# Causal attention: the diagonal mask moved from TensorE matmuls to a VectorE add-and-max and a GpSimd select

## The chip, the cores and the metric

The kernel runs on one core of a Trainium2 chip. The metric is the device time of one execution in microseconds. Three runs of the kernel before took 887.12, 888.29 and 894.76 us; the median, 888.29 us, is the time before.

## What is computed

Two transformer layers over x of 4 x 512 x 128. The change is in the first part, causal attention with 16 heads of 8:

```python
scores = jnp.einsum('bhid,bhjd->bhij', Q, K) / scale
QJ = jnp.einsum('bhid,hde->bhie', jnp.tanh(Q), J_attn)
delta = jnp.einsum('bhie,bhje->bhij', QJ, jnp.tanh(K))
scores = scores + lambda_attn * delta
causal = jnp.triu(jnp.ones((S, S), dtype=bool), k=1)
scores = jnp.where(causal, -jnp.inf, scores)
probs = jax.nn.softmax(scores, axis=-1)
out = jnp.einsum('bhij,bhjd->bhid', probs, V)
```

It stands between a layer norm and a residual add. Behind it come a routed feed-forward layer, a state-space layer and a second routed feed-forward layer, each with its layer norm and residual.

## The kernel before

The four stages run one after the other, each in a block of its own, with hand-written semaphores. Attention takes about the first 262 us.

Queries and keys, with their tanh features, are split into three bf16 parts each and stacked in QA and KA (96 rows), so that one bf16 matmul gives scores in full precision. Three more rows hold the negated row maxima, so that the score matmul subtracts them. Heads go in groups of four: four batch elements times four groups make 16 groups q.

The loops of all engines run over steps t = -2 to 17 and units u = 0 to 9 of a step. A step t does four things at once:

- **Scores of group t**, ten units (`scores_unit`, L601). Scores are computed transposed (keys on partitions) and only for the causal blocks, so a unit is 512 columns of PSUM, in one of two buffers `st`. ScalarE takes the exponential of each unit into `probs` (`exponential`, L468). Every key tile j has one diagonal block, its first 128 columns, half of which must be masked. `scores_t` (L593) does this with a second matmul (L599): identity times `mask_k`, which adds -1e30 in PSUM ahead of the exponential.
- **Row maxima of group t + 2**, eight units (`maximum_unit`, L617): two heads times 1, 2, 3 or 4 key tiles of 128 columns, into one of two buffers `mx`. Here too a second matmul for each head (L627) adds the mask `mask_q` to the diagonal block. VectorE reduces both heads of a unit in one instruction (`maximum`, L338, the reduction is L342). PE may write a buffer again when `mx_read` says that it is read. After units 0 and 1 VectorE splits the maxima of group t + 1 into three bf16 parts (`maximum_parts`, L345, first instruction L351); PE turns them at unit 3, and ScalarE sends them into the stacks with a DMA.
- **Value products of group t - 1** (`probs_values`, L561) ahead of unit 2, fp32, once all ten exponentials are done. PE's order puts them between scores and maxima of unit 1 and those of unit 2. ScalarE copies the result, PE turns it at unit 7 (L576), VectorE divides by the denominator after its fifth maximum (`outputs`, L358).
- **Work on other batch elements**: projections of queries (u = 1), keys (u = 5) and J (u = 9) in the last step of each four, values in the next; the output projection (L586, heads turned at u = 0, projected at u = 5) in steps 5, 9, 13 and at the end. The splitting into parts is shared: VectorE makes the bf16 casts (`first_part` L327, `second_part` L334), GpSimd the remainders (`rest_of` L233, `last_part` L237). GpSimd has a plain queue, L286 to L291: for each batch element and feature, wait, remainder, wait, last part. SP spreads the parts with DMAs.

GpSimd has nothing else to do in attention after its start (memsets, a few DMA issues for the first batch element).

Of the kernel before, what the change touches and what calls it, by code (L numbers as in the profile page):

```python
# [12 lines left out]
ALU = mybir.AluOpType  # L13
# [34 lines left out]
FIRST_BF16 = (("ident_b", P), ("mask_q", P), ("mask_k", P))  # L48
# [72 lines left out]
def attention(nc, x_sb, A, packs, C):  # L121
# [7 lines left out]
    with ExitStack() as ctx:  # L129
# [7 lines left out]
        mask_q, mask_k = C["mask_q"], C["mask_k"]  # L137
# [9 lines left out]
        V = sb("V", [P, 2, TT, H, HP])  # L147
        row_max = sb("row_max", [P, 2, TT, GROUP])
# [21 lines left out]
        max_rows = [sem("max_rows0"), sem("max_rows1")]  # L170
        st_psum, exp_done, pv_psum, ot_ready = sem("st_psum"), sem("exp_done"), sem("pv_psum"), sem("ot_ready")
# [4 lines left out]
        ST_UNITS, MX_UNITS = 10, 8  # L176
        SPREADS = 4 * len(Q_ORDER)
# [55 lines left out]
        def rest_of(eng, x):  # L233

            return eng.tensor_tensor(rest[:, x, :], feat[:, x, :], parts[:, x, 0, :], ALU.subtract)  # L235
# [36 lines left out]
        @block.gpsimd  # L272
        def _(pool):

            nc.gpsimd.memset(V[:], 0.0).then_inc(padded, 1)
            pool.wait_ge(padded, 1)
            nc.gpsimd.memset(V[:, :, :, :, HD:HD + 1], 1.0).then_inc(padded, 1)
            pool.wait_ge(padded, 2)

            nc.gpsimd.memset(KA[ROWS:ROWS + 3, :, :, :].bitcast(F32), TWO_ONES).then_inc(padded, 1)  # L280
            pool.wait_ge(padded, 3)
            for x in range(4):
                pool.wait_ge(hi_ready, x + 1)
                for blk in pool_blocks(x):
                    spread(nc.gpsimd, stacked_pool, 0, x, blk)
            for b in range(1, B):  # L286
                for x in range(4):
                    pool.wait_ge(hi_ready, 4 * b + x + 1)
                    rest_of(nc.gpsimd, x).then_inc(rest_ready, 1)
                    pool.wait_ge(mid_ready, 4 * b + x + 1)  # L290
                    last_part(nc.gpsimd, x).then_inc(lo_ready, 1)  # L291

        @block.vector
        def _(dve):
# [43 lines left out]
            def maximum(q, i):  # L338
                p, r = divmod(i, TT)
                m = MX_UNITS * q + i  # L340
                dve.wait_ge(mx_psum, m + 1)
                nc.vector.reduce_max(row_max[:, q % 2, r, 2 * p:2 * p + 2], mx[:, m % 2, :, 0:P * (r + 1)],  # L342
                                     AX_X).then_inc(mx_read, 1)

            def maximum_parts(q):  # L345

                dve.wait_ge(mx_read, MX_UNITS * (q + 1))
# [167 lines left out]
        def _(pe):  # L515
# [45 lines left out]
            def probs_values(q):  # L561

                b, g = divmod(q, NG)
                pe.wait_ge(exp_done, ST_UNITS * (q + 1))
# [28 lines left out]
            def scores_t(out, q, a, j):  # L593

                b, g = divmod(q, NG)
                h = GROUP * g + a
                mm(out, KA[0:ROWS + 3, b % 2, h, j * P:(j + 1) * P], QA[0:ROWS + 3, b % 2, h, j * P:S],  # L597
                   start=True, stop=False)
                return mm(out[:, 0:P], ident_b[:], mask_k[:], start=False, stop=True)  # L599
# [17 lines left out]
            def maximum_unit(q, i):  # L617
# [3 lines left out]
                if m >= 2:  # L621
                    pe.wait_ge(mx_read, m - 1)
                for a in range(2):
                    h = GROUP * g + 2 * p + a
                    mm(mx[:, m % 2, a, 0:P * (r + 1)], QA[0:ROWS, b % 2, h, tiles[r]],  # L625
                       KA[0:ROWS, b % 2, h, 0:P * (r + 1)], start=True, stop=False)
                    last = mm(mx[:, m % 2, a, tiles[r]], ident_b[:], mask_q[:], start=False, stop=True)  # L627
# [885 lines left out]
def host_arrays(inputs):  # L1513
# [22 lines left out]
    c["ident_b"], c["mask_q"], c["mask_k"] = np.eye(P), mask, mask.T  # L1536
# [46 lines left out]
```

## Time and profile before

| | us |
|---|---|
| median of three runs | 888.29 |
| lowest, highest | 887.12, 894.76 |
| profiled execution, own time | 892.41 |
| its span, first to last instruction | 890.6 |

The profile shows one execution. Busy time of an engine is the time in which it ran an instruction; matmuls overlap in the pipeline, so two durations in a row can add up to more than the time between their starts. A row of a timeline gives the start in us from the span's start, the duration (of all that are merged into the row, from the first start to the last end), the engine, the line of the kernel and the operation with its output and inputs, how many are merged (xN), and in brackets how long the engine was idle before it and what ended that. Rows of groups give the count, the busy sum in us, the mean duration in ns and the idle time ahead of them.

### The profile page before, as it was taken

The numbers are of one execution on the slowest core, as the hardware profiler recorded it, in microseconds if no ns is written. First come the engines' busy times: TensorE is split into PE (matmuls) and PEld (weight loads), VectorE is DVE, ScalarE is ACT, GpSimd is POOL, SyncE is SP. The second block draws the span as 40 slices with busy tenths as digits, with TensorE's granted clock in tenths as the row PEclk, the third lists the DMA queues.
The fourth block names the chain that finished last, engine by engine and source line by source line (L and its number), as shares of the span: only waits on it lengthen the run. The fifth ranks groups of instructions, "written<-read, shape, count | busy, mean of one in ns | idle before, by whom it ended". The sixth has DMA issues, their size and how long they took to land. (4 is left out here: it accounts for less than half of the span.)

```text
span 890.6 us, 11121 instructions
## 1 busy us (share of the span) xinstructions
PE 619.6 (70%) x3677; PEld 379.4 (43%) x3677; DVE 641.8 (72%) x926; ACT 385.5 (43%) x726; POOL 436.9 (49%) x239
## 2 busy tenths in 40 slices
PE   3389999999965788346764875686566664788881
PEld 0245565555535677212221321232222234677771
DVE  7477766866326554489999999999999977544443
ACT  3035656646531333284652655366444321333332
POOL 6121120400000577148956885697599900577771
PEclk9999999999985799667986999699789875799997
DMA  3612030400007112100000000000000015111115
GB/s 100 198 56 89 22 124 2 135 11 3 2 1 261 31 47 47 60 0 0 0 1 0 0 1 0 0 1 1 0 0 0 1 45 215 30 48 47 48 44 156
DMA packets 34524, 40.67 MB, mean 46 GB/s; under 512 B 3888, under 2 KB 29808, under 8 KB 34352
## 3 DMA queue, kind: packets, MB, share of 16 engines
q1 hardware_dynamic: 29632, 30.74, 10.4%
q0 software_dynamic: 4608, 9.19, 3.8%
q8 instruction: 23, 0.38, 0.2%
q10 hardware_dynamic: 240, 0.20, 0.1%
q14 instruction: 21, 0.17, 0.1%
HBM read 20.12 MB, written 7.21 MB: 31 GB/s over the span
## 5 line engine op out<-in xcount | busy, mean ns | idle before, releaser
L1312 POOL TENSOR_TENSOR m_inflow<-m_dx,m_b_all 128x1024 f32<-128x1024 f32 x64 | 237.1, 3733 | 26.1 <-ACT m_b_all L1408 25.8
L1497 PE MATMUL m_out<-m_seen,pack_later_f 128*128 128x512 f32 x256 | 152.1, 725 | 92.9 <-DVE m_seen L1260 92.9
L1271 DVE TENSOR_TENSOR_SCAN m_state<-m_decay,m_inflow 128x1024 f32<-128x1024 f32 x64 | 197.3, 3084 | 4.3 <-POOL m_inflow L1312 4.3
L978 POOL DMA_INDIRECT f_xs<-f_tokens,f_token x62 | 65.7, 1059 | 189.4 <-DVE f_token L859 171.1
L342 DVE TENSOR_REDUCE a_row_max<-a_mx 128x2 f32<-128x256 f32 (+3 forms) x128 | 102.6, 821 | 50.5 <-PE a_mx L627 50.0
L482 ACT ACTIVATE a_probs<-a_st 128x512 f32<-128x512 f32 x160 | 91.8, 596 | 80.3 <-PE a_st L599 78.1
L1497 PEld LDWEIGHTS m_out<-m_seen,pack_later_f 128*128 128x128 f32 x256 | 51.9, 221 | 169.9 <-DVE m_seen L1260 129.0
L1408 ACT COPY m_b_all<-m_b 128x512 f32<-128x512 f32 x64 | 37.3, 583 | 129.1 <-PE m_b L1457 100.2
L1412 ACT ACTIVATE m_decay<-m_rate,m_a_neg 128x511 f32<-128x511 f32 x128 | 85.4, 717 | 0.8 <-DVE m_state L1271 0.7
L992 POOL DMA_INDIRECT f_pair_y<-f_y,f_pair x62 | 69.9, 1127 | 29.8 <-ACT f_y L950 16.6
L889 DVE TENSOR_TENSOR f_hid<-f_sg,f_p_u 128x384 f32<-128x384 f32 x62 | 34.4, 554 | 68.1 <-PE f_p_u L1055 68.1
L625 PE MATMUL a_mx<-a_KA,a_QA 96*128 96x128 bf16 (+3 forms) x256 | 70.9, 330 | 17.0 <-DMA a_QA<-a_parts 13.4
L1260 DVE TENSOR_TENSOR m_seen<-m_state,m_c 128x1024 f32<-128x1024 f32 x64 | 76.6, 1197 | 0.0
L597 PE MATMUL a_st<-a_QA,a_KA 99*128 99x512 bf16 (+3 forms) x256 | 67.6, 309 | 7.4 <-ACT a_probs L482 7.1
L882 DVE COPY f_w_now<-f_w_all 128x1152 f32 x62 | 48.6, 784 | 23.9 <-issue 18.7
L235 POOL TENSOR_TENSOR a_rest<-a_feat,a_parts 128x512 f32<-128x512 f32 x12 | 14.4, 1201 | 101.0 <-DVE a_parts L332 101.0
L627 PE MATMUL a_mx<-pack_first_bf 128*128 128x128 bf16 x256 | 55.8, 236 | 0.0
L1055 PE MATMUL f_p_g<-f_xsT,f_w_now 128*128 128x128 f32 x372 | 55.5, 288 | 0.0
L1064 PE MATMUL f_p_y<-f_w_now,f_hid 128*128 128x128 f32 x372 | 52.6, 278 | 0.9 <-ACT f_y L950 0.9
L1055 PE MATMUL f_p_u<-f_xsT,f_w_now 128*128 128x128 f32 x372 | 53.2, 281 | 0.0
L1055 PEld LDWEIGHTS f_p_g<-f_xsT,f_w_now 128*128 128x128 f32 x372 | 49.0, 201 | 0.6
L1457 PE MATMUL m_b<-m_bc,pack_later_bf 96*128 96x512 bf16 x64 | 28.4, 444 | 28.9 <-ACT m_b_all L1408 26.0
(198 smaller groups left out, 1042.1 us busy)
## 6 DMA issues: line engine op xcount, KB each, us to landing
f_w_all<-in_f_w SPq DMA_DIRECT2D x16, 576.0 KB, 7.5
a_QA<-a_parts SPq DMA_DIRECT2D x44, 128.0 KB
a_KA<-a_parts SPq DMA_DIRECT2D x44, 128.0 KB
f_back<-f_pair_y SPq DMA_DIRECT2D x12, 256.0 KB, 4.0
f_tokens<-f_xn SPq DMA_DIRECT2D x8, 256.0 KB, 2.3
pack_later_bf<-in_later_bf SPq DMA_DIRECT2D x1, 1056.0 KB, 8.7
x_sb<-in_x SPq DMA_DIRECT2D x4, 256.0 KB, 4.7
out<-x_sb SPq DMA_DIRECT2D x4, 256.0 KB, 2.5
```

The costliest lines, as they stand in the source:

```text
L342: nc.vector.reduce_max(row_max[:, q % 2, r, 2 * p:2 * p + 2], mx[:, m % 2, :, 0:P * (r + 1)], AX_X).then_inc(mx_read, 1)
L482: nc.scalar.activation(dst, src, ACT.Exp).then_inc(exp_done, 1)
L597: mm(out, KA[0:ROWS + 3, b % 2, h, j * P:(j + 1) * P], QA[0:ROWS + 3, b % 2, h, j * P:S], start=True, stop=False)
L625: mm(mx[:, m % 2, a, 0:P * (r + 1)], QA[0:ROWS, b % 2, h, tiles[r]], KA[0:ROWS, b % 2, h, 0:P * (r + 1)], start=True, stop=False)
L978: nc.gpsimd.indirect_dma_start(xs[:, s % RING, :], None, tokens, bass.IndirectOffsetOnAxis(ap=token[:, s:s + 1], axis=0)).then_inc(xs_in[s ...
L992: nc.gpsimd.indirect_dma_start(pair_y, bass.IndirectOffsetOnAxis(ap=pair[:, s:s + 1], axis=0), y[:, s % RING, :], None).then_inc(y_out[s % ...
L1055: last = mm(to[:, k, c:c + P], w_now[:, r, w0 + c:w0 + c + P], xsT[:, k, :], start=True, stop=True)
L1260: nc.vector.tensor_tensor(seen[:, k, :, :], state[:, i % 3, :, :], p_c[:, k, :].rearrange("p (o t) -> p o t", o=1) .broadcast_to([P, HALVE ...
L1271: nc.vector.tensor_tensor_scan(state[:, i % 3, :, :].rearrange("p h t -> p (h t)"), decay[:, i % AHEAD, :, :].rearrange("p h t -> p (h t)" ...
L1312: nc.gpsimd.tensor_tensor(inflow[:, k, :, :], dx[:, b % 2, :, :], b_all[:, k, :] .rearrange("p (o t) -> p o t", o=1) .broadcast_to([P, HAL ...
L1412: last = nc.scalar.activation(decay[:, k, half, 1:], rate[:, b % 2, half, 1:], ACT.Exp, scale=a_neg[:, half, n:n + 1])
L1497: last = mm(p_out[:, b % 2, :], w_out[:, half, :], seen[:, k, half, :], start=False, stop=(n == DS - 1 and half == HALVES - 1))
```

## The change

The mask matmuls go, at both places. In their stead:

- The maxima are taken by VectorE with an instruction that adds a mask and keeps the running maximum: `tensor_tensor_reduce`, which adds one row of `mask_wide` (bf16, 384 zeros and then the 128-column mask, cut so that the mask falls on the last block) to the scores in PSUM, writes the sums into an unused tile `junk`, and gives the maximum of one head. It takes one head at a time, so a unit needs two instructions, and `mx_read` counts two for a unit. A further wait guards `junk`.
- The scores go into the exponential unmasked. GpSimd then sets the masked half of each diagonal block of `probs` to zero, in place, with `affine_select`: eight instructions a group, each on two blocks of 128 columns. Units 1, 2, 3, 4 and 6, 7, 8, 9 of the exponentials are followed by one each.
- The value products wait for the eight selects as well.
- GpSimd's queue is laid out anew: it follows the steps and units, selects first and the remainders of the next batch element at given units.

```diff
-FIRST_BF16 = (("ident_b", P), ("mask_q", P), ("mask_k", P))
+FIRST_BF16 = (("ident_b", P), ("mask_wide", S))
...
+        junk = sb("junk", [P, 2, 2, S], BF16)
...
+        MASK_AFTER = {1: (0, 0), 2: (0, 1), 3: (0, 2), 4: (0, 3), 6: (1, 0), 7: (1, 1), 8: (1, 2), 9: (1, 3)}
+        MASKS = len(MASK_AFTER)
...
-            for b in range(1, B):
-                for x in range(4):
-                    pool.wait_ge(hi_ready, 4 * b + x + 1)
-                    rest_of(nc.gpsimd, x).then_inc(rest_ready, 1)
-                    pool.wait_ge(mid_ready, 4 * b + x + 1)
-                    last_part(nc.gpsimd, x).then_inc(lo_ready, 1)
+            def rests(b, x):
+                pool.wait_ge(hi_ready, 4 * b + x + 1)
+                rest_of(nc.gpsimd, x).then_inc(rest_ready, 1)
+
+            def lasts(b, x):
+                pool.wait_ge(mid_ready, 4 * b + x + 1)
+                last_part(nc.gpsimd, x).then_inc(lo_ready, 1)
+
+            def mask(q, u):
...
+                p, part = MASK_AFTER[u]
+                pool.wait_ge(exp_done, ST_UNITS * q + u + 1)
+                pair = probs[:, q % 2, 2 * p:2 * p + 2, :]
+                if part in (0, 3):
+                    first = 0 if part == 0 else 2 * S
+                    blocks = pair[:, :, first:first + P]
+                else:
+                    blocks = pair[:, part - 1, S:2 * S].rearrange("p (n c) -> p n c", c=P)[:, 0:TT:TT - 1, :]
+                nc.gpsimd.affine_select(out=blocks, in_=blocks, pattern=[[0, 2], [1, P]], compare_op=ALU.is_ge, fill=0.0,
+                                        base=0, channel_multiplier=-1).then_inc(masked, 1)
+
+            a_side = {6: [(rests, 0)], 9: [(rests, 1), (lasts, 0)]}
+            b_side = {1: [(rests, 2), (lasts, 1)], 3: [(rests, 3)], 4: [(lasts, 2)], 8: [(lasts, 3)]}
+            for t in range(FIRST, LAST + 1):
+                b = (t + 1) // NG + 1
+                for u in range(ST_UNITS):
+                    if 0 <= t < NQ and u in MASK_AFTER:
+                        mask(t, u)
+                    for first, side in ((-1, a_side), (0, b_side)):
+                        if b < B and t >= first and t % NG == first % NG:
+                            for job, x in side.get(u, ()):
+                                job(b, x)
...
             def maximum(q, i):
                 p, r = divmod(i, TT)
                 m = MX_UNITS * q + i
+                n = P * (r + 1)
                 dve.wait_ge(mx_psum, m + 1)
-                nc.vector.reduce_max(row_max[:, q % 2, r, 2 * p:2 * p + 2], mx[:, m % 2, :, 0:P * (r + 1)],
-                                     AX_X).then_inc(mx_read, 1)
+                if m >= 2:
+                    dve.wait_ge(mx_read, 2 * (m - 1))
+                for a in range(2):
+                    nc.vector.tensor_tensor_reduce(out=junk[:, m % 2, a, 0:n], in0=mx[:, m % 2, a, 0:n],
+                                                   in1=mask_wide[:, S - n:S], scale=1.0, scalar=-3e38,
+                                                   op0=ALU.add, op1=ALU.max,
+                                                   accum_out=row_max[:, q % 2, r, 2 * p + a:2 * p + a + 1]
+                                                   ).then_inc(mx_read, 1)
...
             def probs_values(q):
 
                 b, g = divmod(q, NG)
+                pe.wait_ge(masked, MASKS * (q + 1))
                 pe.wait_ge(exp_done, ST_UNITS * (q + 1))
...
-                mm(out, KA[0:ROWS + 3, b % 2, h, j * P:(j + 1) * P], QA[0:ROWS + 3, b % 2, h, j * P:S],
-                   start=True, stop=False)
-                return mm(out[:, 0:P], ident_b[:], mask_k[:], start=False, stop=True)
+                return mm(out, KA[0:ROWS + 3, b % 2, h, j * P:(j + 1) * P], QA[0:ROWS + 3, b % 2, h, j * P:S],
+                          start=True, stop=True)
...
                 if m >= 2:
-                    pe.wait_ge(mx_read, m - 1)
+                    pe.wait_ge(mx_read, 2 * (m - 1))
                 for a in range(2):
                     h = GROUP * g + 2 * p + a
-                    mm(mx[:, m % 2, a, 0:P * (r + 1)], QA[0:ROWS, b % 2, h, tiles[r]],
-                       KA[0:ROWS, b % 2, h, 0:P * (r + 1)], start=True, stop=False)
-                    last = mm(mx[:, m % 2, a, tiles[r]], ident_b[:], mask_q[:], start=False, stop=True)
+                    last = mm(mx[:, m % 2, a, 0:P * (r + 1)], QA[0:ROWS, b % 2, h, tiles[r]],
+                              KA[0:ROWS, b % 2, h, 0:P * (r + 1)], start=True, stop=True)
```

## Rows read from the trace of the kernel before

**Rows 1.** The page, busy time of each engine over the span.
```profile
PE 619.6 (70%) x3677; PEld 379.4 (43%) x3677; DVE 641.8 (72%) x926; ACT 385.5 (43%) x726; POOL 436.9 (49%) x239
```

**Rows 2.** Windows: stretch, length, busy PE PEld DVE ACT POOL, clock, DMA share, GB/s.
```profile
200.00:220.00 20.00, 18.62 (x203) 11.98 (x196) 14.06 (x27) 12.45 (x24) 0.00 (x0) 1.00 0.01 3
240.00:260.00 20.00, 14.52 (x134) 7.80 (x134) 1.65 (x6) 10.55 (x20) 0.00 (x0) 0.99 0.01 1
```

**Rows 3.** PE's timeline in a plain step.
```profile
191.59 0.22 PE L599 MATMUL a_st<-pack_first_bf 128*128 128x128 bf16 x1
191.65 0.22 PE L597 MATMUL a_st<-a_QA,a_KA 99*128 99x128 bf16 x1
...
193.81 0.28 PE L625 MATMUL a_mx<-a_KA,a_QA 96*128 96x256 bf16 x1 [0.47 <-DVE a_row_max L342]
...
198.71 2.36 PE L569 MATMUL a_pv<-a_probs,a_V 128*32 128x512 f32 x32
201.00 0.34 PE L597 MATMUL a_st<-a_QA,a_KA 99*128 99x384 bf16 x1
```

**Rows 4.** VectorE's timeline, the same plain step.
```profile
188.63 0.16 DVE L351 TENSOR_SCALAR a_max_rest<-a_row_max 128x16 f32<-128x16 f32 x1
...
195.52 0.26 DVE L365 RECIPROCAL a_den<-a_misc 128x16 f32<-128x16 f32 x1 [0.48 <-PE a_misc L576]
...
196.02 2.60 DVE L342 TENSOR_REDUCE a_row_max<-a_mx 128x2 f32<-128x768 f32 x3
...
199.42 0.17 DVE L351 TENSOR_SCALAR a_max_rest<-a_row_max 128x16 f32<-128x16 f32 x1
...
202.00 0.96 DVE L342 TENSOR_REDUCE a_row_max<-a_mx 128x2 f32<-128x768 f32 x1 [1.57 <-PE a_mx L627]
203.31 1.56 DVE L342 TENSOR_REDUCE a_row_max<-a_mx 128x2 f32<-128x1024 f32 x2 [0.36 <-PE a_mx L627]
```

**Rows 5.** VectorE's timeline, the marks of other kinds of steps.
```profile
96.93 0.17 DVE L351 TENSOR_SCALAR a_max_rest<-a_row_max 128x16 f32<-128x16 f32 x1
...
110.03 0.53 DVE L351 TENSOR_SCALAR a_max_rest<-a_row_max 128x16 f32<-128x16 f32 x1
...
121.42 0.16 DVE L351 TENSOR_SCALAR a_max_rest<-a_row_max 128x16 f32<-128x16 f32 x1
...
173.34 0.17 DVE L351 TENSOR_SCALAR a_max_rest<-a_row_max 128x16 f32<-128x16 f32 x1
```

**Rows 6.** Groups by form, the row maxima's largest and smallest.
```profile
L342 DVE TENSOR_REDUCE a_row_max<-a_mx 128x2 f32<-128x1024 f32 x32 | 39.1, 1221 | 6.3 <-PE a_mx L627 6.1
...
L342 DVE TENSOR_REDUCE a_row_max<-a_mx 128x2 f32<-128x256 f32 x32 | 13.4, 419 | 12.1 <-PE a_mx L627 11.8
```

**Rows 7.** VectorE's timeline, twelve of its smallest instructions back to back.
```profile
14.79 0.87 DVE L102 BATCH_NORM_AGGREGATE a_mv<-a_stats 128x2 f32<-128x6 f32 x12
```

**Rows 8.** GpSimd: two memsets in its timeline, and the remainder's group by form.
```profile
0.75 3.51 POOL L275 MEMSET a_V<- 128x4096 f32 x1 [0.29 <-POOLq L1572]
4.32 0.31 POOL L277 MEMSET a_V<- 128x128 f32 x1
...
L235 POOL TENSOR_TENSOR a_rest<-a_feat,a_parts 128x512 f32<-128x512 f32 x12 | 14.4, 1201 | 101.0 <-DVE a_parts L332 101.0
```

**Rows 9.** Timelines of VectorE and GpSimd where a cast and a remainder meet.
```profile
103.76 0.42 DVE L332 CAST a_parts<-a_feat 128x512 bf16<-128x512 f32 x1
...
108.23 1.27 DVE L332 CAST a_parts<-a_feat 128x512 bf16<-128x512 f32 x1
...
108.06 1.16 POOL L239 TENSOR_TENSOR a_parts<-a_rest,a_parts 128x512 bf16<-128x512 f32 x1 [2.65 <-DVE a_parts L336]
```

**Rows 10.** The page, group of the scan in the state-space stage.
```profile
L1271 DVE TENSOR_TENSOR_SCAN m_state<-m_decay,m_inflow 128x1024 f32<-128x1024 f32 x64 | 197.3, 3084 | 4.3 <-POOL m_inflow L1312 4.3
```

**Rows 11.** VectorE's timeline at the start, and the constant pack's DMA issue (KB, us to landing).
```profile
5.45 6.81 DVE L304 TENSOR_SCALAR a_xn<-x_sb,a_mv,a_rstd 128x128 f32<-128x128 f32 x4
...
pack_first_bf<-in_first_bf SPq DMA_DIRECT2D x1, 96.0 KB, 4.1
```

More of the change, by code:

```diff
@@ L135, in attention @@
         ident, ident_b, bq, bk, lam, bv, bo = (C[n] for n in ("ident", "ident_b", "bq", "bk", "lam", "bv", "bo"))
-        mask_q, mask_k = C["mask_q"], C["mask_k"]
+        mask_wide = C["mask_wide"]
         bqs = sb("bqs", [P, 1])
@@ L170, in attention @@
         max_rows = [sem("max_rows0"), sem("max_rows1")]
+        masked = sem("masked")
         st_psum, exp_done, pv_psum, ot_ready = sem("st_psum"), sem("exp_done"), sem("pv_psum"), sem("ot_ready")
@@ L340, in maximum @@
                 m = MX_UNITS * q + i
+                n = P * (r + 1)
                 dve.wait_ge(mx_psum, m + 1)
-                nc.vector.reduce_max(row_max[:, q % 2, r, 2 * p:2 * p + 2], mx[:, m % 2, :, 0:P * (r + 1)],
-                                     AX_X).then_inc(mx_read, 1)
+                if m >= 2:
[6 more added lines that the diff above has]
+                                                   ).then_inc(mx_read, 1)
             def maximum_parts(q):
-                dve.wait_ge(mx_read, MX_UNITS * (q + 1))
+                dve.wait_ge(mx_read, 2 * MX_UNITS * (q + 1))
                 if q >= 2:
@@ L1535, in host_arrays @@
     mask = np.where(after, -1e30, 0.0)
-    c["ident_b"], c["mask_q"], c["mask_k"] = np.eye(P), mask, mask.T
+    c["ident_b"], c["mask_wide"] = np.eye(P), np.concatenate([np.zeros((P, S - P)), mask], axis=1)
     for tag, names in (("f0", ("router_w", "gate_w", "up_w", "down_w")),
```

## Prediction

> **What bounds the kernel now.** I read the page first. PE is busy for 620 us of the 890.6 us span, VectorE for 642 us, and no engine is full over the whole [rows 1]. So the question is what binds in the stage that is changed, and that is the first 262 us. The table of windows says it: in a window of pure attention PE is busy for 18.62 of 20 us, VectorE for 14.06, ScalarE for 12.45 and GpSimd not at all [rows 2]. PE is the limit there. The other three stages are not touched, and they start when attention ends, so what attention gains or loses is the kernel's.
>
> The matmul durations overlap, so a busy sum does not give the price of a matmul; the starts do. In PE's timeline a mask matmul starts at 191.59 and the next matmul at 191.65: a slot of 58 ns at the 2.4 GHz level [rows 3]. The reader is to see a gap there as well: at 193.81 PE has waited 0.47 us for a row maximum. PE is the limit, but only just.
>
> The work goes in steps, one per group of four heads. In VectorE's timeline the first instruction after the eighth pair of a step (line 351) marks its length: 188.63 to 199.42, 10.79 us [rows 4]. There are 18 steps (t = -2 to 15): six plain ones of 10.7 to 12.1 us; three with the output projection (173.34 to 188.63, 15.29 us [rows 4, 5]); two that begin a new batch element's features (96.93 to 110.03, 13.1 us) and three that finish them (110.03 to 121.42, 11.39 us [rows 5]); two before the first scores; and two at the end without maxima.
>
> **What goes.** 512 mask matmuls, 32 a step. At 58 ns a step loses 1.86 us of PE work, 29.7 us in all. If PE stayed the limit everywhere, the kernel would take 859 us. It does not stay the limit.
>
> **What VectorE gets.** Eight reductions over two heads a step become sixteen add-and-max instructions over one head each. Columns stay: 5120 a step. Between the 1024-column and the 256-column reductions lie 802 ns for 768 columns, 1.044 ns a column, and a fixed part of 152 ns in the duration [rows 6]. Back to back part of that overlaps: the pair at 203.31 takes 1.56 us with 0.42 for its second, which so starts 1.14 us after the first: 1.07 us of columns and 0.07 us of fixed slot [rows 4, 6]. The new instruction is not in the trace. It streams one operand from PSUM and one from SBUF, writes a tile, and gives a one-column result too. Its column price I take as the reduction's, which also carries a running maximum.
>
> Its fixed slot, f, decides the case. The low end is the reduction's own 0.07 us. The high end is that nothing overlaps and the second result costs a fixed part of its own: twice 152 ns, 0.30 us [rows 6]. I take 0.14 us: the reduction's slot and that of one tiny instruction, since twelve of them in a run of 0.87 us are 67 ns apart [rows 7]. It is nearest to these two rows because the operation has two results, a stream and a column.
>
> The Trainium skill, "VectorE: DVE Perf Modes", section "Two Vector instructions with no wait between them", counts an operation that also writes out its accumulator as two instructions. No run here shows it yet; by that rule the low end could not be had, and the gain of the first rival below would be gone.
>
> **A plain step.** With less on PE, the loop that limits runs through both engines. PE may fill the maxima buffer of unit u only after VectorE has read unit u-2, and the 2.3 us of value products (198.71 to 201.00 [rows 3]) stand between units 1 and 2. So the loop is: VectorE finishes unit 7; PE does unit 1 of the next step, the value products, scores and unit 2; VectorE does units 2 to 7. Today the first leg runs from 198.1 (196.02 + 0.87 + 1.14 + 0.07) to 202.00, 3.9 us [rows 4]; six mask slots lie in it, so it becomes 3.55. The second leg has 4352 columns (4.54 us), twelve fixed slots, 0.5 us of output scaling, and about 0.3 us of the present 0.48 us wait for the transposed outputs: 5.34 + 12f. A step is then 8.89 + 12f: 10.57 us at f = 0.14, against 10.79. PE's own work would be 8.9 us at most, and ScalarE is busy for 12.45 of 20 us, 6.7 us a step [rows 2]; neither limits. Break-even is f = 0.158. Six steps: -1.3 us.
>
> **The other steps**, each at f = 0.14. Output projection: 3.3 us of PE work stands between units 4 and 5, and only units 5 to 7 count behind it; masks save 0.9 us, six slots of (0.14 - 0.07) give 0.4 back: -0.5 each, -1.5. New features begun: PE has some 2.8 us more, so it saves about 1 us and 12 slots take 0.8 back: -0.2 each, -0.4. Features finished: VectorE is the limit there already, with gaps of about 1.2 us in 11.4. It gets 16f - 8 x 0.07 = 1.68 us, of which the gaps take 0.5: +1.2 each, +3.5. First two steps (maxima alone): +1.68 less 16 mask slots at 107 ns, half of them hidden: +0.8 each, +1.6. Last two: ScalarE and PE take turns, half of the 0.93 us saved counts: -0.5 each, -1.0. Sum +0.9 us.
>
> **What GpSimd gets.** Eight selects a step over 128 x 256 elements, in place. The low end of one is a memset: 3511 - 311 ns for 3968 elements is 0.81 ns each, and 0.2 us fixed: 0.41 us. The high end is the two-input operation, 1201 ns for 512: 0.6 to 0.8 us for 256 [rows 8]. I take 0.5, nearer to the memset, as one operand is read. That is 4 us a step on an engine that is idle in plain steps; in a step that finishes features it has five of its 1.16 us operations too, 9.8 us of 12.6. They cover each other only if nothing before them waits long: its queue now has the selects between the remainders, so a late VectorE cast holds the next select, and PE's value products behind that. The last select starts when exponential 9 is done, about 197.9; the value products start at 198.71, so 0.5 us and two semaphore hops fit. If VectorE limits, this cover stays, and I cost the wait at nothing; without it, 0.2 us a step.
>
> The selects have a second price. At 108.23 a cast on VectorE that takes 0.42 us elsewhere took 1.27 us, while a GpSimd operation ran from 108.06 to 109.22 [rows 9]. In plain steps the small casts of the maxima lie under the value products. In the three steps that finish features, five casts each lose about 0.1 us (busy share 0.38 times a mean rest of 0.25): +1.5 us. The Trainium skill's "SBUF — State Buffer", section "Who interferes with whom", says that a VectorE copy in a two-port mode and GpSimd lock each other out for a whole instruction, and it speaks against this change; the trace agrees, with 1.27 against 0.42 us.
>
> The constant pack grows from 96 to 160 KB at the start. VectorE is in its first normalisation until 12.26 us, and the pack, issued in the first 3 us, lands 4.1 us later [rows 11]: 5 us of cover. The new wait of VectorE on itself asks for the unit before last and is met.
>
> **Sum.** +0.9 + 1.5 = +2.4 us. The profiled execution took 892.41 us around its span of 890.6, 4.1 above the median of 888.29; a difference does not depend on that, so 888.3 + 2.4 = 890.7 us. Each 0.01 us of f is worth 194 slots, 1.9 us. About 1% (8.9 us) is what a measurement of this kernel can tell from no change.
>
> **Rivals.** (1) The new instruction costs no more than the reduction, f = 0.07: plain -6.4, projection -2.7, begun -2.0, finished 0, first -0.4, last -1.0, casts +1.5: -11 us, 877. For it: both are single instructions on the same columns. Against: the second result. (2) The other side: VectorE becomes the limit. At f = 0.30 the sum is +34, 922 us; at 0.22, +18, 906; it is slower by 1% from f = 0.17. For it: VectorE is nearly full in the steps that finish features, and gates PE for 0.47 us of a plain step now. Against: nothing overlapping at all is worse than any neighbour here. (3) The selects cost 1.0 us: GpSimd needs 13.8 us in three steps of 12.6 (+3.6), the value products wait 0.5 us sixteen times (+8), casts lose twice as much: +15, 904. The Trainium skill's lock-out rule works this way too, since a select that waits behind a cast is late for PE. (4) The running maximum goes at the scan's rate, 3084 ns for 1024 columns [rows 10]: three times the columns' price, over 150 us lost. The reduction's rate speaks against it.
>
> **Chances.** Forecast (f 0.10 to 0.18, selects hidden) 0.42; rival 1 0.23; rival 2 0.23; rival 3 0.10; rival 4 0.02. Rival 1 with its edge gives faster 0.24; the forecast's own range is 882 to 898, nearly all within 1%: 0.43; slower 0.33. The range of 8 in 10 cuts a tenth at each side: 876 to 911 us.
>
> **What would show it.** After: VectorE's new instruction at 128 columns some 0.27 us apart back to back; a plain step of 10.3 to 10.9 us; PE's waits for row maxima up from 0.5 to over 2 us a step, PE busy down to about 15 of 20 us; the granted clock as in the last steps, where PE is busy for 14.52 of 20 us at 0.99 [rows 2]; a finishing step near 12.6 us. A plain step near 9.7 would prove rival 1, 11.5 rival 2, a value product released by GpSimd rival 3. If the clock fell to 1.2 GHz in the thinner stretches, the sum is wrong whatever f is.

## The result, and the profile after

The changed kernel takes 894.17 us (median of 20 runs, 887.38 to 898.87) against 887.65 us for the kernel before (median of 20, 884.61 to 894.76): a ratio of 1.0067, 95% interval 1.0045 to 1.0089. It is slower by 6.5 us, and that is within 1%. The profiled execution has a span of 896.2 us against 890.6. Attention, marked by the first instruction of the next stage on VectorE, ends at 269.45 us instead of 264.33, so 5.1 of the 5.6 us lie in it.

The page of the changed kernel, the row that answers to [rows 1]:

```profile
PE 609.6 (68%) x3165; PEld 350.2 (39%) x3165; DVE 655.7 (73%) x1310; ACT 385.2 (43%) x726; POOL 487.0 (54%) x367
```

Its windows (stretch, length, busy PE, PEld, DVE, ACT, POOL, granted clock, DMA share, GB/s). The 20 us rows answer to [rows 2]; the 2 us rows lie around the first output projection:

```profile
120.00:140.00 20.00, 18.60 (x123) 9.22 (x122) 12.43 (x59) 7.93 (x15) 4.81 (x11) 0.74 0.15 52
200.00:220.00 20.00, 16.93 (x144) 7.89 (x143) 16.33 (x79) 12.79 (x24) 6.42 (x16) 1.00 0.01 2
240.00:260.00 20.00, 14.70 (x101) 5.70 (x100) 1.10 (x4) 10.98 (x21) 5.76 (x15) 0.83 0.00 1
...
126.00:128.00 2.00, 2.00 (x10) 1.46 (x10) 1.05 (x8) 0.90 (x2) 0.41 (x1) 1.00 0.05 14
128.00:130.00 2.00, 2.00 (x9) 1.36 (x8) 0.00 (x0) 0.00 (x0) 0.00 (x0) 0.63 0.00 0
130.00:132.00 2.00, 2.00 (x8) 1.06 (x8) 1.47 (x5) 1.17 (x2) 0.00 (x0) 0.50 0.00 0
...
136.00:138.00 2.00, 2.00 (x13) 0.65 (x15) 1.99 (x12) 1.19 (x2) 0.61 (x2) 0.50 0.00 0
138.00:140.00 2.00, 2.00 (x32) 0.64 (x21) 0.70 (x4) 0.00 (x0) 0.00 (x0) 0.81 0.00 0
```

In plain steps (200 to 220) PE's load fell from 18.62 to 16.93 us and VectorE's rose to 16.33, at full clock. Around the projection the clock is at 1.2 GHz (0.50) from about 128.5 to 138.7 us. The same stretch of the kernel before:

```profile
128.00:130.00 2.00, 2.00 (x14) 1.40 (x14) 0.69 (x1) 0.33 (x1) 0.00 (x0) 1.00 0.05 16
130.00:132.00 2.00, 2.00 (x11) 1.52 (x10) 0.69 (x1) 0.86 (x2) 0.00 (x0) 0.51 0.03 8
132.00:134.00 2.00, 2.00 (x15) 1.25 (x13) 1.72 (x4) 0.60 (x1) 0.00 (x0) 0.63 0.00 0
134.00:136.00 2.00, 1.56 (x18) 0.95 (x16) 2.00 (x6) 1.84 (x4) 0.00 (x0) 1.00 0.00 0
```

There it is down for some 3.4 us and back before 134. Over the window of 40 to 240 us the granted clock is 0.97 before and 0.91 after. With only the levels 0.5 and 1, that is 200 x 2 x (1 - 0.97) = 12 us at 1.2 GHz before and 36 us after.

The changed kernel's VectorE timeline (start, duration, operation): two instructions of the maxima's parts, the first of them beside a GpSimd remainder (the POOL row), two of the new instructions back to back, and three marks of plain steps. They answer to [rows 4, 5]:

```profile
109.83 1.15 POOL L239 TENSOR_TENSOR a_rest<-a_feat,a_parts 128x512 f32<-128x512 f32 x1
109.93 1.09 DVE L393 TENSOR_TENSOR a_max_rest<-a_max_rest,a_max_parts 128x16 f32<-128x16 f32 x1
...
111.26 0.18 DVE L395 TENSOR_TENSOR a_max_parts<-a_max_rest,a_max_parts 128x16 bf16<-128x16 f32 x1
...
180.16 0.69 DVE L379 CUSTOM_DVE_ANT_0 a_junk<-a_mx,pack_first_bf 128x512 bf16<-128x512 f32 x1
180.77 0.08 DVE L379 DVE_READ_ACCUMULATOR2_ANT a_row_max<- 128x1 f32 x1
180.77 0.28 DVE L379 CUSTOM_DVE_ANT_0 a_junk<-a_mx,pack_first_bf 128x128 bf16<-128x128 f32 x1
180.98 0.08 DVE L379 DVE_READ_ACCUMULATOR2_ANT a_row_max<- 128x1 f32 x1
...
202.97 0.17 DVE L391 TENSOR_SCALAR a_max_rest<-a_row_max 128x16 f32<-128x16 f32 x1
213.07 0.17 DVE L391 TENSOR_SCALAR a_max_rest<-a_row_max 128x16 f32<-128x16 f32 x1
223.16 0.17 DVE L391 TENSOR_SCALAR a_max_rest<-a_row_max 128x16 f32<-128x16 f32 x1
```

A one-head maximum of 512 columns takes a slot of 0.61 us (180.16 to 180.77), of 128 columns 0.21. Less the columns (0.535 and 0.134 at 1.044 ns) the fixed slot f is 0.08 us, nearly the old reduction's 0.07. The column result is an instruction of its own, but it starts together with the next main one. The last two plain steps are 10.10 and 10.09 us, against 10.79 and 10.71.

Groups by form of the changed kernel (count, busy us, mean ns, idle before), which answer to [rows 6] and give what [rows 8] only bounded:

```profile
L379 DVE CUSTOM_DVE_ANT_0 a_junk<-a_mx,pack_first_bf 128x512 bf16<-128x512 f32 x64 | 41.6, 687 | 1.8 <-PE a_mx L665 1.5
L379 DVE DVE_READ_ACCUMULATOR2_ANT a_row_max<- 128x1 f32 x256 | 21.1, 82 | 0.0
L311 POOL TENSOR_SCALAR_AFFINE_SELECT a_probs<-a_probs 128x256 f32<-128x256 f32 x128 | 52.8, 415 | 112.9 <-ACT a_probs L522 112.1
```

Its waits between 70 and 270 us (engine, line, releaser: total us, times, longest):

```profile
PEld a_mx L665 <- DVE a_row_max L379: 14.4, 20, 1.1
PE a_mx L665 <- DVE a_row_max L379: 8.2, 15, 0.8
PEld a_pv L610 <- POOL a_probs L311: 4.6, 8, 1.4
PE a_pv L610 <- POOL a_probs L311: 1.7, 3, 1.2
```

The marks give every step, from one execution of each kernel. By kinds, forecast (the casts counted where they lie) and measured change in us:

| steps | forecast | marks before | marks after | change |
|---|---|---|---|---|
| first two | +1.6 | 11.77 (the second; the first ends at 50.73 in both) | 11.07 | -0.7 |
| six plain | -1.3 | 11.33 11.60 12.06 10.79 10.79 10.71 | 11.31 10.20 11.98 11.31 10.10 10.09 | -2.3 |
| two begin features | -0.4 | 13.10 13.09 | 12.85 12.86 | -0.5 |
| three finish features | +3.5 and +1.5 | 11.50 11.39 11.40 | 12.93 12.55 13.20 | +4.4 |
| three with projection | -1.5 | 15.37 15.29 13.72 | 16.19 15.79 12.75 | +0.4 |
| last two | -1.0 | 29.69 | 33.54 | +3.85 |
| sum | +2.4 | | | +5.1 |

The first four kinds came out at the forecast or better; what the forecast did not have is a loss of some 6.7 us in the projection steps and at the end.

### The profile page after: what moved, and what is told of

Read it like the earlier page. It is cut to its first block and busy times, and to the rows that moved or that the text cites. A ratio compares the mean times of both kernels' runs of the same rounds, so it can differ in the third digit from the quotient of the medians.

```text
span 896.2 us, 10737 instructions
## 1 busy us (share of the span) xinstructions
PE 609.6 (68%) x3165; PEld 350.2 (39%) x3165; DVE 655.7 (73%) x1310; ACT 385.2 (43%) x726; POOL 487.0 (54%) x367
## 5 line engine op out<-in xcount | busy, mean ns | idle before, releaser
L1351 POOL TENSOR_TENSOR m_inflow<-m_dx,m_b_all 128x1024 f32<-128x1024 f32 x64 | 234.7, 3693 | 29.3 <-ACT m_b_all L1447 29.0
L379 DVE CUSTOM_DVE_ANT_0 a_junk<-a_mx,pack_first_bf 128x128 bf16<-128x128 f32 (+3 forms) x256 | 111.8, 486 | 39.3 <-PE a_mx L665 38.1
L311 POOL TENSOR_SCALAR_AFFINE_SELECT a_probs<-a_probs 128x256 f32<-128x256 f32 x128 | 52.8, 415 | 112.9 <-ACT a_probs L522 112.1
L665 PE MATMUL a_mx<-a_KA,a_QA 96*128 96x128 bf16 (+3 forms) x256 | 64.5, 343 | 25.1 <-DMA a_QA<-a_parts 14.2
L1094 PEld LDWEIGHTS f_p_u<-f_xsT,f_w_now 128*128 128x128 f32 x372 | 48.4, 198 | 0.0
```

The lines of the kernel that those rows point to most:

```text
L379: nc.vector.tensor_tensor_reduce(out=junk[:, m % 2, a, 0:n], in0=mx[:, m % 2, a, 0:n], in1=mask_wide[:, S - n:S], scale=1.0, scalar=-3e38, ...
L665: last = mm(mx[:, m % 2, a, 0:P * (r + 1)], QA[0:ROWS, b % 2, h, tiles[r]], KA[0:ROWS, b % 2, h, 0:P * (r + 1)], start=True, stop=True)
L1094: last = mm(to[:, k, c:c + P], w_now[:, r, w0 + c:w0 + c + P], xsT[:, k, :], start=True, stop=True)
L1351: nc.gpsimd.tensor_tensor(inflow[:, k, :, :], dx[:, b % 2, :, :], b_all[:, k, :] .rearrange("p (o t) -> p o t", o=1) .broadcast_to([P, HAL ...
```

## The experiments

Three theories. A: PE with less work is granted 2.4 GHz for less of the time, and that eats what the missing matmuls give. B: VectorE's added slots cost the time. C: GpSimd's selects cost it, as late releases of the value products or as load beside VectorE. Each ratio is against runs of the kernel before that were taken beside the experiment. All results together, by how the maxima and the scores are masked:

| maxima masked by | scores: PE | scores: GpSimd | scores: not at all |
|---|---|---|---|
| PE | 1 (the kernel before) | 1.0033 select_only | |
| VectorE's add-and-max | 1.0020 add_max_only | 1.0067 (the change) | 0.9972 no_selects |
| not at all | 0.9912 score_masks | 1.0028 plain_max | 0.9968 no_masks |

The intervals are 0.002 to 0.0035 to either side. All kernels of the table but the kernel before and score_masks have GpSimd's new queue, in which the remainders and last parts of the features come in another order. So two cells in one row or column can differ by the queue as well.

**no_masks.** Neither mask matmuls nor selects; plain two-head reductions. The mask is left out of the computation. GpSimd keeps the queue of the change, without the selects. TensorE's part against the kernel before:

```diff
-                    mm(mx[...], QA[...], KA[...], start=True, stop=False)
-                    last = mm(mx[:, m % 2, a, tiles[r]], ident_b[:], mask_q[:], start=False, stop=True)
+                    last = mm(mx[...], QA[...], KA[...], start=True, stop=True)
-                return mm(out[:, 0:P], ident_b[:], mask_k[:], start=False, stop=True)
```

> Leaves out all masking of the diagonal blocks: no mask matmuls, plain two-head reductions, no selects; the output holds no causal mask within a diagonal block. It is the change without anything in its place, so it prices the removed 512 matmuls alone. Theory A (the clock: with less work PE is granted 2.4 GHz less often): the 29.7 us of removed slots come back only in part, 5 to 12 us faster than before, with stretches of the attention at a granted clock below 0.9 that before did not have. Theory B (VectorE's sixteen instructions eat the gain, the clock is the same): with eight reductions a plain step is 8.89 + 6 x 0.07 = 9.3 us against 10.79, 18 to 22 us faster. Theory C (GpSimd's selects hold VectorE or PE): as B.

884.74 us, 0.9968 (0.9934 to 1.0002). 29.7 us of matmul slots are gone, no other engine has anything more to do, and about 3 us come of it, less than even theory A expected, and the interval includes no gain. So in this kernel the slots of all masks together are worth little, whatever is put in their place. The clock from 40 to 240 us is 0.93.

**plain_max, select_only, add_max_only.** Each has a part of the change: the selects with unmasked maxima; the selects with maxima masked on PE; add-and-max with scores masked on PE. Against the changed kernel:

```diff
 plain_max
-                for a in range(2):
-                    nc.vector.tensor_tensor_reduce(... in1=mask_wide[:, S - n:S] ...)
+                nc.vector.reduce_max(row_max[:, q % 2, r, 2 * p:2 * p + 2], mx[:, m % 2, :, 0:P * (r + 1)], AX_X)
 select_only: the same, and after each maxima matmul
+                    last = mm(mx[:, m % 2, a, tiles[r]], ident_b[:], mask_wide[:, S - P:S], start=False, stop=True)
 add_max_only
+                return mm(out[:, 0:P], ident_b[:], mask_k[:], start=False, stop=True)
-                        mask(t, u)
```

> The change with the row maxima taken by the two-head reduction over the unmasked scores (a maximum over more keys is as good a shift for the softmax, as long as nothing underflows), the selects kept. Against no_masks it adds the selects alone, against the change it takes the sixteen add-and-max instructions away. Theory A: near no_masks, 4 to 10 us faster than before, clock still low in places. Theory B: 15 to 20 us faster than before. Theory C: the selects cost most, so within 3 us of the changed kernel (+6.5 us against before), and some 10 us over no_masks.

> The other half: selects on GpSimd for the weights, while the maxima keep their mask matmuls and the two-head reduction. PE loses 0.93 us a step, VectorE nothing. Theory A: 2 to 6 us faster, a few stretches of low clock. Theory B: 8 to 12 us faster. Theory C (selects hold VectorE's casts in the steps that finish features and the value products wait for the last select): 2 us faster to 4 us slower, and most of the change's loss in the steps that finish features.

> One half of the change: add-and-max for the row maxima, while the scores keep their mask matmuls and there are no selects. Its slots are 0.08 us (a 512-column instruction 0.61 us after the one before it). PE loses 16 slots of 58 ns a step, 0.93 us. Theory A: most of the clock stays, since PE keeps half the masks: plain steps 10.2 to 10.4, 3 us faster to 1 us slower than before. Theory B: VectorE gets 0.7 us a step and the steps that finish features go up by over 1 us each: 0 to 4 us slower. Theory C: 3 to 6 us faster, as GpSimd is idle.

891.68 us, 1.0028 (1.0005 to 1.0052); 892.16 us, 1.0033 (1.0006 to 1.006); 890.63 us, 1.0020 (0.9995 to 1.0044). Either half of the change alone is already slower than before, or no faster. In the three finishing steps the marks show add_max_only at 12.16, 12.06, 12.07 us (+0.67 on average over the kernel before) and select_only at 13.11, 12.30, 12.31 (+1.14): so each half costs something there, the queue's new order included. In the last plain steps they show 10.40 and 10.38. The clock from 40 to 240 us is 0.96 in both, hardly below the 0.97 of the kernel before, so theory A by itself does not say where the missing slots went.

**filled.** The change plus 512 idle matmuls with the mask's shape, each overwritten by the real one that follows.

```diff
+                    mm(mx[:, m % 2, a, tiles[r]], ident_b[:], mask_wide[:, S - P:S], start=True, stop=True)
+                mm(out[:, 0:P], ident_b[:], mask_wide[:, S - P:S], start=True, stop=True)
```

> The changed kernel with the 512 mask matmuls put back as idle work: each runs ahead of the real matmul, into the same columns, and is overwritten. PE's work is that of before, VectorE and GpSimd do what they do in the change. Theory A (PE made thinner loses clock): the granted clock is that of before in every stretch and the whole costs at most 1% more than the change without them, although it does 29.7 us more of PE work: 886 to 896 us. Theory B (only VectorE's added slots and GpSimd's locks cost): PE's 1.86 us a step comes on top wherever PE limits, some 8 to 15 us over the changed kernel, 902 to 909 us.

898.66 us, 1.0104 (1.0073 to 1.0134). Putting all 29.7 us of slots back costs 0.37%, 3.3 us (the intervals overlap): the mirror of no_masks. The clock from 40 to 240 us is back at 0.97. In this run the clock is kept, and the slots are paid for it. The time lies between what A and B expected.

**after_gap, plain_max_gap.** Six idle matmuls a step where PE tends to wait, in the change and in plain_max.

```diff
+                        if u in (8, 9, 0) and t >= 1:
+                            idle_work(2)      # mm(pv[:], ident_b[:], mask_wide[:], start=True, stop=True)
```

> The changed kernel with six idle matmuls of 512 columns a step, 1.3 us of PE work, written to the value products' bank while it is free: two each after the scores of units 8, 9 and 0, where PE waits for exponentials and maxima. Theory A: more work makes it faster; granted clock up in the stretches at 0.83, 3 to 8 us faster than the changed kernel's 894. Theory B: 0 to 6 us slower than the changed kernel.

> plain_max (two-head reductions over unmasked scores, selects kept) with the same idle matmuls. Theory A: faster than plain_max by 4 to 10 us, 880 to 887 us, the fastest so far. Theory B: as plain_max or slower, 891 to 897 us.

891.57 us, 1.0035 (1.0018 to 1.0052), and 890.16 us, 1.0013 (0.9992 to 1.0034). Work that computes nothing makes the changed kernel 0.3% faster, with the clock at 0.96 instead of 0.91; in plain_max the difference of 0.0015 is within the intervals. This is for A, for up to a half of the loss, but the intervals of the change and of after_gap overlap.

**no_selects.** The change without the selects and PE's wait for them; the weights stay unmasked.

```diff
-                pe.wait_ge(masked, MASKS * (q + 1))
-                        mask(t, u)
```

> The changed kernel without GpSimd's selects and without the wait for them; leaves out the masking of the weights, so the output holds unmasked diagonal blocks. Theory C (selects lock VectorE out and are late for the value products): 4 to 8 us faster than the changed kernel, with VectorE's casts and subtractions back at their old durations. Theories A and B: at most 2 us faster.

886.42 us, 0.9972 (0.9946 to 0.9999). The selects cost 0.95% in the change (8.4 us) and 0.6% in plain_max. Against no_masks this kernel has only add-and-max more: 0.0004, nothing that can be measured. PE's work is the same in both, and the clock from 40 to 240 us is 0.96 here and 0.93 in no_masks: how thin PE is does not set the clock alone. Theory B is not the main cause here; score_masks below shows a case in which it may well count.

**selects_elsewhere.** The selects work on a separate tile, which GpSimd fills with zeros at the start, and PE does not wait.

```diff
+                blocks = elsewhere[:, p, part, :, :]
-                pe.wait_ge(masked, MASKS * (q + 1))
```

> The changed kernel with its 128 selects issued at the same places and after the same exponentials, but on a separate tile of zeros, and TensorE's pv matmuls do not wait for them. It leaves out the masking of the weights; all else is computed. It tells the two halves of theory C apart: without selects at all the kernel was at 0.9972 of the kernel before (886.4 us), with them at 1.0067 (894.2), so they cost some 8 us. If they cost by loading GpSimd, so that its own later jobs (a remainder and a last part in each of the finishing steps) come late and VectorE's tensor operations stand beside them, this one is at 892 to 894. If they cost by being late for the pv matmuls that wait (2.9 us of pv's waits in the profile), it is at 886 to 888, and the finishing steps fall from 12.9 to 12.0 us or less. In between: both. Theory A expects no clock below 0.855 here, and a time that goes with the clock.

889.83 us, 1.0017 (0.9996 to 1.0039), halfway. The load on GpSimd costs 0.45% and the wait for the selects 0.5%, each give or take 0.3. The finishing steps stay at 12.82, 12.55 and 13.12 us without the wait, against 12.71, 11.88 and 11.88 in no_selects, so what the selects cost there is load. The difference to the change shows elsewhere: the first projection step is 13.91 us instead of 16.19 and the next 10.19 instead of 11.98. But from 120 to 140 us the clock is at 1.00 here and at 0.74 in the change, and the three times that PE's row names a select as what it waited for, 1.7 us in all, lie in finishing steps and at the end. How a wait in one step comes to cost time in another, by the clock or otherwise, is not shown.

**score_masks.** The kernel before without the maxima's mask matmuls. The unmasked maximum is a bound on the masked one, and the sum that divides takes the difference out, so nothing has to replace them. The scores stay masked on PE.

```diff
-                    mm(mx[...], QA[...], KA[...], start=True, stop=False)
-                    last = mm(mx[:, m % 2, a, tiles[r]], ident_b[:], mask_q[:], start=False, stop=True)
+                    last = mm(mx[...], QA[...], KA[...], start=True, stop=True)
```

> The kernel before, without the mask matmuls of the row maxima alone: its plain two-head reductions then take maxima over unmasked scores (which are bounds on the masked ones, so that the exponentials stay at most one, and the division by their sum takes the difference out), and the scores keep their mask matmuls. No add-and-max, no selects, the result is the reference's. It takes 14.8 us of slots off TensorE (256 matmuls of 58 ns) and adds nothing to any other engine. Theories B and C expect a gain of a good part of what was there without any masks (3.6 us): 885 to 886, as neither has anything to price. Theory A expects less, 886 to 888, with a mean clock below the 0.867 of the kernel before.

881.61 us, 0.9912 (0.9883 to 0.9941), better than any theory had it. Half the slots (14.8 us) give 7.8 us; taking the other half too (no_masks) gives 5 us of that back (the two intervals overlap by a little). One row of each, the window of 40 to 240 us, score_masks first:

```profile
40.00:240.00 200.00, 179.36 (x1476) 98.09 (x1476) 136.16 (x275) 114.00 (x210) 28.26 (x24) 0.97 0.16 51
```

and no_masks:

```profile
40.00:240.00 200.00, 171.92 (x1212) 83.41 (x1211) 137.26 (x272) 112.69 (x208) 28.60 (x24) 0.93 0.16 50
```

The thinner kernel has 28 us at 1.2 GHz where the other has 12, and its last two steps take 31.88 us against 28.96. It speaks for theory A: less work on the engine that limits, and a longer time. It does not prove it, since no_masks also has GpSimd's new queue. In the middle finishing step, at full clock and with the same work on VectorE, it takes 11.61 us against 11.02. A small cast there, in score_masks and then in no_masks beside a remainder:

```profile
108.02 0.17 DVE L352 CAST a_max_parts<-a_max_rest 128x16 bf16<-128x16 f32 x1
...
105.92 1.15 POOL L238 TENSOR_TENSOR a_rest<-a_feat,a_parts 128x512 f32<-128x512 f32 x1
106.02 1.08 DVE L382 CAST a_max_parts<-a_max_rest 128x16 bf16<-128x16 f32 x1
```

score_masks also reopens theory B. add_max_only has the same PE work and no selects, and beside it only add-and-max and the new queue: 1.0020 against 0.9912, 1.1% or 9.6 us, with the intervals apart. Its last two finishing steps are 12.06 and 12.07 us against 11.02 each, its projection steps 15.15, 14.61 and 14.33 against 14.90, 13.07 and 12.01. So the same VectorE work costs nothing that can be measured without score masks on PE, and up to 9.6 us with them. No run has the old kernel with the new queue alone.

**after_wide_bias, score_masks_wide_bias.** The projection's bias matmul multiplies the identity with bo on 128 rows, instead of one row of ones with one row of bo. (It has 128 columns a tile, not 512 as the expectation says.)

```diff
-                    last = mm(misc[:, tiles[t]], one[:], bo[0:1, :], start=False, stop=True)
+                    last = mm(misc[:, tiles[t]], ident[:], bo[:], start=False, stop=True)
```

> The changed kernel, with one edit in the projection alone: the matmul that adds the bias row to each output tile (one row of ones against one row of bo, 512 columns in fp32) becomes the identity against bo on all 128 rows, the same columns and the same result. Its slots should stay what they are; it only makes the array's 128 rows work where one did. In the changed kernel's profile the clock falls to 1.2 GHz in the projections (at 128.5 us, until 138.7). Theory A (the thinner TensorE loses its clock) expects, if the one-row matmuls are part of why it falls there, fewer slices at 1.2 GHz, a mean clock of 0.86 to 0.87 instead of 0.85, and 3 to 5 us less than the changed kernel: 889 to 891 beside 888 for the kernel before. Theories B (VectorE's added slots) and C (GpSimd's selects) expect no difference: 894. If A holds but the fall has to do with how long TensorE stands idle and not with the rows that it uses, also 894.

> The run before (mask matmuls for the scores alone, plain two-head maxima), with the projection's bias matmul on 128 rows instead of one as in the first run of this call. The candidate for a version that beats both kernels. Theory A with the one-row matmuls as part of the cause: 3 us or more below the run without this edit, 882 to 884, mean clock 0.87 or over. Theories B and C, and A without such a part: the same as that run, 885 to 888.

881.63 us, 0.9919 (0.989 to 0.9947), and 872.99 us, 0.9821 (0.979 to 0.9851). By the medians one line gives 12.5 us in the changed kernel and 8.6 in score_masks, where 3 to 5 us and 3 us or more were expected. PE's timeline in the first projection tells why. The changed kernel:

```profile
125.99 0.49 PE L630 MATMUL a_misc<-pack_first_f,a_OnT 128*128 128x128 f32 x2 [0.36 <-ACT a_neg_max L497]
126.41 0.48 PE L631 MATMUL a_misc<-pack_first_f,a_one 1*128 1x128 f32 x2
126.82 0.49 PE L630 MATMUL a_misc<-pack_first_f,a_OnT 128*128 128x128 f32 x2
...
128.48 0.80 PE L630 MATMUL a_misc<-pack_first_f,a_OnT 128*128 128x128 f32 x2
129.21 0.79 PE L631 MATMUL a_misc<-pack_first_f,a_one 1*128 1x128 f32 x2
129.94 0.61 PE L638 MATMUL a_st<-a_QA,a_KA 99*128 99x512 bf16 x1
```

and after_wide_bias:

```profile
126.67 0.39 PE L631 MATMUL a_misc<-pack_first_f 128*128 128x128 f32 x2
126.89 0.39 PE L630 MATMUL a_misc<-pack_first_f,a_OnT 128*128 128x128 f32 x2
127.11 0.39 PE L631 MATMUL a_misc<-pack_first_f 128*128 128x128 f32 x2
...
128.00 0.39 PE L631 MATMUL a_misc<-pack_first_f 128*128 128x128 f32 x2
128.23 0.38 PE L638 MATMUL a_st<-a_QA,a_KA 99*128 99x512 bf16 x1
```

Between one row and the next lie 0.415 us with the one-row matmul and 0.22 without, at the full clock in both. The weight loads (PEld) say where the rest was, in the changed kernel:

```profile
126.41 0.29 PEld L631 LDWEIGHTS a_misc<-pack_first_f,a_one 1*128 1x128 f32 x2
126.82 0.30 PEld L630 LDWEIGHTS a_misc<-pack_first_f,a_OnT 128*128 128x128 f32 x2
```

and in after_wide_bias:

```profile
126.56 0.30 PEld L631 LDWEIGHTS a_misc<-pack_first_f 128*128 128x128 f32 x2
126.78 0.30 PEld L630 LDWEIGHTS a_misc<-pack_first_f,a_OnT 128*128 128x128 f32 x2
```

With heights that alternate between 1 and 128, a load starts no earlier than its own matmul's row (126.41 in both tables). With one height throughout, it starts 0.11 us ahead (126.56 for 126.67), under the matmul before. In bf16, where the heights alternate between 99 and 128, [rows 3] has 58 ns from row to row, so a change of height alone does not cost this. Eight rows a projection save 1.56 us, the four projections 6.2. The rest, about 6 of 12.5 us in the changed kernel, I put down to the clock, which is 0.95 from 40 to 240 us instead of 0.91: after_wide_bias shows 1.00 in the stretch where the changed kernel was at 0.63 and 0.50:

```profile
128.00:130.00 2.00, 2.00 (x17) 1.43 (x16) 1.50 (x6) 1.08 (x2) 0.20 (x1) 1.00 0.00 0
130.00:132.00 2.00, 1.62 (x11) 0.63 (x8) 1.97 (x9) 1.78 (x4) 1.12 (x4) 1.00 0.00 0
```

The three projection steps are 13.40, 11.81 and 10.32 us there, against 16.19, 15.79 and 12.75. score_masks_wide_bias is the fastest of all: 1.8% below the kernel before, with a clock of 0.99 from 40 to 240 us. Beside it the change's own two ideas still cost 8.6 us (881.63 against 872.99).

## Why the prediction came out as it did

The number was right: 890.7 forecast, 894.2 measured, within 1%, and inside both ranges. The way to it was right in part, and two errors had opposite signs: f was too high, and the clock and the selects' wait were costed at nothing. That they cancelled is luck.

**What goes.** 58 ns a slot and the warning that PE does not stay the limit held. no_masks prices all 29.7 us of slots at 3 us, and filled at 3.3; score_masks gets 7.8 us out of 14.8.

**The new instruction.** The term that failed is f: I took 0.14 us and it is 0.08, at the low end. The reason given, that an operation with two results pays for two slots, is wrong: the column result overlaps the next stream. The Trainium skill, "VectorE: DVE Perf Modes", section "Two Vector instructions with no wait between them", counts two instructions. The trace agrees on the count (x256 reads of 82 ns), yet the second takes no slot of its own, so the low end could be had. At 0.01 us of f for 1.9 us, the error is 11.6 us, and the sum at f = 0.08 would have been 879.

**A plain step.** The loop through both engines held: 8.89 + 12f is 9.85 us at the measured f, and the last two plain steps are 10.10 and 10.09. The waits of the maxima's matmuls for VectorE between 70 and 270 us rose to 8.2 us in all (0.6 a step), less than the 2 us a step that I gave as a sign, and PE is busy for 16.93 of 20 us, not 15.

**The finishing steps.** +1.5 each against a forecast of +1.2 and 0.5 for the casts. The split was different: add-and-max alone +0.67, the selects alone +1.14, each with the new order of GpSimd's queue, which the sum has no term for and which may be worth 0.6 us a step (11.61 against 11.02). The lock is in the trace as forecast, and falls on more than the casts: at 109.93 a tensor-tensor of 16 columns takes 1.09 us beside a GpSimd remainder, and the next one, at 111.26, takes 0.18. The Trainium skill's "SBUF — State Buffer", section "Who interferes with whom", says that a VectorE instruction with two SBUF inputs contends with a GpSimd instruction that reads SBUF; this row agrees.

**The selects.** 0.41 us each, the low end of the bound. What failed is the hiding: the wait was costed at nothing and the locks at 1.5 us. no_selects and selects_elsewhere price the whole at some 8 us, about half of it the wait. In the last plain steps it is nothing, as argued (10.09 with and without selects). PE's own waits for a select are 1.7 us, 1.2 of them at the end; what else the wait costs does not show as a wait of PE, and how it comes about stays open. That is the wait of rival 3, at half its price, though the selects take 0.41 us and not the 1.0 that rival 3 asked for.

**Projection and last steps.** -2.5 us forecast, +4.2 measured. Here the clock took its part, which the prediction named as what would make it wrong but gave no price or chance: filled, with every select and add-and-max but at 1.00 from 240 to 260 us, does the last two steps in 30.99 us against 33.54. I read 0.99 in the last steps of [rows 2] as a sign that a thinner PE keeps its clock; the changed kernel has 0.83 in the same window. What I did not see is that the clock of the kernel before already fell after each projection.

**Rivals.** Rival 1 had f right and its 877 us wrong, for want of the clock and the selects. Rivals 2 and 4 are out: f is far from 0.17, and the columns go at the reduction's rate.

**What stays open.** How much of the loss is the clock's: kernels with the same PE work (the change, plain_max, no_masks, selects_elsewhere, no_selects) have 0.91, 0.92, 0.93, 0.93 and 0.96 from 40 to 240 us, and no_masks at 0.93 is as fast as no_selects at 0.96. What the new queue costs by itself, and with it what add-and-max costs in add_max_only. Why the clock falls where it does: the wide bias changes the slots and the rows used at once, and the two were not taken apart. The kernel before with the wide bias alone was not run, so that line's worth there is not known. Clocks and marks are of one execution of each kernel.

## What to carry to other kernels

Work taken from an engine that is only just the limit is worth a part of its slots (here 3 us of 29.7, or 7.8 of 14.8): price the next limit, and look at where the granted clock is already low. A part's price depends on what stands beside it: the same add-and-max cost nothing in one pair of kernels and up to 1.1% in another. When an experiment keeps a side effect of the change, such as a queue's new order, it is not the change's parts alone that are compared. Before moving a mask to another engine, ask whether it is needed: dropping it for the maxima gave 0.9%, moving it cost 0.2 to 0.7%. An operation in place between the exponentials and the matmul that waits for all of them needs slack in every kind of step, not in the plain one alone.

## What the runs showed of the hardware that was not expected

- A one-row fp32 matmul between 128-row ones costs more than a 128-row one: 0.415 us from row to row against 0.22. Each weight load starts with its own matmul's row, where with 128 rows throughout it starts 0.11 us ahead.
- The add-and-max with a column result costs a slot of 0.08 us beside its columns, though its profile has a second instruction of 82 ns.
- The granted clock fell to 1.2 GHz in the middle of a projection in which PE was busy for 2.00 of 2.00 us, and stayed there for some 10 us in which PE was busy for 1.65 us or more of every 2; in the kernel before it came back after 3.4.
- A GpSimd select of 128 x 256 fp32 elements in place takes 0.41 us.
